# Chunk 0's input product in two column halves, the starting state's parts on GpSimd, and the input weights loaded first

## What was changed

ScalarE's queue issues the load of `wx[0]` ahead of that of the biases. The starting state is split into its three parts by GpSimd, in its own queue. The four input products of chunk 0 take only the columns of steps 0 to 3 ahead of step 0; the columns of steps 4 to 7 are taken one gate at a time, behind the early products that follow the even halves of steps 0 to 3, each after a wait until ScalarE has read the bank for that step.

```diff
@@ gpsimd
+            pool.wait_ge(w_cond, 16)
+            nc.gpsimd.tensor_scalar(h0[:, :], cond[:, :], 2.0 * H_SCALE, None, ALU.mult).then_inc(start_ready, 1)
+            pool.wait_ge(start_ready, 1)
+            nc.gpsimd.tensor_tensor(h0_rest[:, :], h0[:, :], top(h0[:, :]), ALU.subtract).then_inc(start_ready, 1)
+            pool.wait_ge(start_ready, 2)
+            nc.gpsimd.tensor_tensor(h0_low[:, :], h0_rest[:, :], top(h0_rest[:, :]), ALU.subtract).then_inc(start_ready, 1)
@@ tensor
+            def first_x_part(q, part):
+
+                g, at = GATE[q], slice(part * TOK // 2, (part + 1) * TOK // 2)
+                pe.matmul(pre[0][0][:, q].rearrange("d s b -> d (s b)")[:, at], wx[0][:, g * D:(g + 1) * D], x_t[:, 0, at],
+                          start=False, stop=False, skip_group_check=True)
+
             for q in range(4):
-                x_part(0, 0, x_t[:, 0], q)
+                first_x_part(q, 0)
             pe.wait_ge(lstm0_w_ready, 1)
...
                 if half % 2 == 0 and (r.n, half // 2) in EARLY_AT:
                     early_part(EARLY_AT.index((r.n, half // 2)))
+                if r.first and half % 2 == 0 and half < STEPS:
+                    pe.wait_ge(gates_ready[0], half // 2 + 1)
+                    first_x_part(half // 2, 1)
@@ scalar
+            act.dma_start(wx[0][:, :], io["L0_cond_Wx"]).then_inc(w_lstm0_x, 16)
             act.dma_start(bias_cols[:, :, :], io["bias_turned"]).then_inc(w_bias0, 16)
-            act.dma_start(wx[0][:, :], io["L0_cond_Wx"]).then_inc(w_lstm0_x, 16)
@@ vector
-            dve.wait_ge(w_cond, 16)
-            nc.vector.tensor_scalar(h0[:, :], cond[:, :], 2.0 * H_SCALE, None, ALU.mult).then_inc(start_ready, 1)
-            dve.wait_ge(start_ready, 1)
-            nc.vector.tensor_tensor(h0_rest[:, :], h0[:, :], top(h0[:, :]), ALU.subtract).then_inc(start_ready, 1)
-            dve.wait_ge(start_ready, 2)
-            nc.vector.tensor_tensor(h0_low[:, :], h0_rest[:, :], top(h0_rest[:, :]), ALU.subtract).then_inc(start_ready, 1)
```

## What the kernel has to compute

```python
xW = jnp.einsum('ntd,dg->tng', x, Wx) + b
def step(carry, xw_t):
    prev_h, prev_c = carry
    preact = xw_t + prev_h @ Wh
    i, f, o, g = jnp.split(preact, 4, axis=1)
    i, f, o, g = sigmoid(i), sigmoid(f), sigmoid(o), tanh(g)
    next_c = f * prev_c + i * g
    next_h = o * jnp.tanh(next_c)
    return ((next_h, next_c), next_h)
c0 = jnp.zeros_like(h0)
_, hs = jax.lax.scan(step, (h0, c0), xW)
```

## Where the time went without the edit

| what | value |
|---|---|
| time, median of 3 runs (lowest to highest) | 323.14 us (322.90 to 323.85) |
| time of the profiled execution | 323.03 us |
| its span in the profile | 321.2 us |
| busy: TensorE / VectorE / ScalarE / GpSimd | 88% / 82% / 64% / 29% of the span |
| chain that ended last: TensorE / VectorE / ScalarE / DMA | 53% / 30% / 10% / 1% of the span |
| share of its 16 DMA engines busy, 2 to 4 us and 4 to 5 us | 0.93 and 0.99 |
| TensorE clock granted, 0 to 12 us, and 13 to 32 us | 1.00 and 0.50 |

### One profiled run, no edit

One profiled execution on the slowest core, in us unless ns is written; L12 is line 12 of the kernel. 1 busy time (PEld: TensorE's weight loads), 2 busy tenths in 40 slices (PEclk: granted clock), 3 DMA queues, 4 the chain that ended last, 5 costly groups with the idle time before them and its releaser, 6 DMA issues.

```text
span 321.2 us, 14753 instructions
## 1 busy us (share of the span) xinstructions
PE 283.7 (88%) x5730; PEld 252.5 (79%) x5730; DVE 263.9 (82%) x1684; ACT 207.0 (64%) x856; POOL 93.9 (29%) x371
## 2 busy tenths in 40 slices
PE   5798889999999999999999999999999998867543
PEld 5465668888998989898989898989898997745442
DVE  3677778789898989898889898988889898876485
ACT  3545455577777777777777676767677777654441
POOL 2333334232323223232323232323232323121351
PEclk9755585555555555555555555555555555555555
DMA  4550000000000000000000000000000000000000
GB/s 135 149 166 8 2 3 2 4 3 2 11 5 10 3 13 2 12 4 11 3 12 3 3 12 3 11 2 12 3 11 6 10 3 12 3 9 2 10 2 17
DMA packets 7841, 5.62 MB, mean 17 GB/s; under 512 B 3416, under 2 KB 6747, under 8 KB 7771
## 3 DMA queue, kind: packets, MB, share of 16 engines
q1 hardware_dynamic: 7483, 4.41, 4.9%
q10 hardware_dynamic: 288, 0.27, 0.3%
HBM read 3.62 MB, written 1.05 MB: 15 GB/s over the span
## 4 chain that ended last, share of the span: by engine, by line
PE 53%; DVE 30%; ACT 10%; issue 5%; DMA 1%; POOL 0%; ACTq 0%; DVEq 0%
PE pre L550 32%; PE pre L524 9%; DVE mixed L1037 6%; DVE h_high L1050 5%; DVE gates L1044 5%; ACT gates L799 4%; DVE inner L1141 4%; ACT cell_tanh L803 4%; PE ps_d L647 2%; PE ps_d L577 2%; DVE h_now L1055 2%; PE ps_a L565 2%; PE ps_c L583 2%; DVE x_tok L1178 1%; DVE centred L1171 1%
## 5 line engine op out<-in xcount | busy, mean ns | idle before, releaser
L550 PEld LDWEIGHTS pre<-h_high,whb 128*128 128x128 bf16 x3048 | 113.5, 107 | 54.6 <-DVE h_high L1050 46.1
L550 PE MATMUL pre<-h_high,whb 128*128 128x16 f16 x3048 | 126.9, 177 | 27.7 <-DVE h_high L1050 25.2
L431 POOL TENSOR_TENSOR h_low<-h_now,h_high 128x16 f16<-128x16 f32 x256 | 58.2, 227 | 213.7 <-DVE h_now L1055 213.7
L550 PE MATMUL pre<-h_low,whb 128*128 128x16 f16 x2032 | 96.0, 176 | 0.1
L803 ACT ACTIVATE cell_tanh<-gates 128x16 f32<-128x16 f32 x256 | 55.3, 216 | 56.1 <-DVE gates L1044 41.5
L799 ACT ACTIVATE gates<-pre 128x64 f32<-128x64 f32 x256 | 56.8, 222 | 44.3 <-PE pre L550 39.1
L550 PEld LDWEIGHTS pre<-h_low,whb 128*128 128x128 bf16 x2032 | 75.6, 105 | 0.8 <-POOL h_low L431 0.2
L524 PE MATMUL pre<-x_t,wx 128*128 128x128 f32 x200 | 74.2, 481 | 1.7 <-ACT wx L753 1.3
L1037 DVE SCALAR_TENSOR_TENSOR mixed<-gates 128x48 f32<-128x48 f32 x256 | 52.8, 206 | 22.5 <-ACT gates L799 17.7
L1050 DVE TENSOR_TENSOR h_high<-mixed,cell_tanh 128x16 f16<-128x16 f32 x256 | 45.0, 176 | 19.5 <-ACT cell_tanh L803 12.1
L811 ACT ACTIVATE relus<-s,kb,kw 128x128 f32<-128x128 f32 x120 | 57.9, 483 | 0.0
(11 more groups left out here) (172 smaller groups left out, 305.5 us busy)
## 6 DMA issues: line engine op xcount, KB each, us to landing
x_beta<-in_x_tokens SPq DMA_DIRECT2D x4, 256.0 KB, 3.9
x_t<-in_x_turned SPq DMA_DIRECT2D x5, 192.0 KB, 3.6
out_x<-o_tok SPq DMA_DIRECT2D x15, 64.0 KB
wh<-in_L_cond_Wh SPq DMA_DIRECT2D x2, 256.0 KB, 3.0
wx<-in_L_cond_Wx ACTq DMA_DIRECT2D x1, 256.0 KB, 3.4
wx<-in_L_cond_Wx SPq DMA_DIRECT2D x1, 256.0 KB, 3.5
x_t<-in_x_turned SPq DMA_DIRECT2D x1, 64.0 KB, 3.5
beta<-in_L_ffn_norm_beta SPq DMA_DIRECT2D x1, 64.0 KB, 3.3
```

Of the source, the lines that this page charges most:

```text
L431: nc.gpsimd.tensor_tensor(h_low[l][p][:, now], h_now[l][:, :], h_high[l][p][:, now], ALU.subtract).then_inc(part_ready[l][1], 1)
L550: mm = pe.matmul(pre[l][p][:, q, s], whb[l][:, wp, g * D:(g + 1) * D], h_part_of(l, was, part, before), start=False, stop=True, skip_group ...
```

## Measured

New time over old: 1.0019, so close to no change.

The changed kernel took 323.94 us (median of 22 runs, 323.50 to 324.49) against 323.45 us (22 runs, 322.90 to 323.85) for the kernel before. The ratio is 1.0019 with a 95% interval of 1.0013 to 1.0026: slower by 0.13 to 0.26%.

The account below looks back on a forecast made before the run. The prediction took one chain to bound the start: wx's load, its scaling, chunk 0's input product, step 0's product; then the recurrence. Sum: 323.14 - 0.55 + 0.2, about 322.8 us, range 322.0 to 323.5 us.

Parts of the forecast that it names:

- The biases land 0.4 us later, near 3.6 us: At the start: biases, sent second behind 256 KB, land at 3.6 instead of 3.2 us; wh's split ends at 6.4 us.
- The biases may land only behind all of wx, near 4.2 us, for 323.4 us: Strongest opposite case: wh's split ends at 6.9 us, start gain gone, added products stay; no chance of its own given.
- wx lands sooner but is scaled no sooner: At the start: ScalarE loses its 0.45 us of slack before scaling wx, so earlier landing brings no earlier scaling.
- The half product takes 1.1 to 1.3 us: Chunk 0's input product: half the columns of a 2.07 us product removed, ending near 6.3 us if started at 5.11.
- the 0.55 us that the start was to win: First steps: they start about 0.55 us earlier, not the 1 us that wh's split would allow at most.
- The added products cost 0.2 us: Behind the early products: four 64-column products overrun 0.17 us of idle TensorE by 0.1 to 0.15, perhaps another 0.1 later.
- The state's parts on VectorE are off the chain, so moving them gives nothing: At the start: moving the parts to GpSimd frees 0.6 us of VectorE that was not on the chain.
- act in the first 16 us alone: Whole kernel: the change acts only in the first 16 us; what is gained there shifts the rest, through the recurrence.

## Looking back

### Why the prediction missed

The prediction was 322.8 us, faster by a third of a microsecond. Measured was 323.94 us against 323.45: slower by 0.13 to 0.26%, and 0.44 us above the upper end of the range (323.5). Of the 1.14 us between 322.8 and 323.94, 0.31 us is the base: the sum started from 323.14 us, the median of three runs, and 22 runs of the same kernel gave 323.45.

**The main cause is the order of the two loads.** With wx sent first, the biases' 4 KB land at 4.94 instead of 3.19 us, and VectorE's split of wh and ScalarE's write and scaling are both queued behind them. The first input product starts 1.22 us later. With this order alone put back, the changed kernel took 322.86 us; with this order alone changed, the old kernel took 324.71 us; the old kernel as it was took 323.30 us on the same chip. The gain that should have paid for it, half of a 2.07 us product, was 0.10 us.

1. *The biases land 0.4 us later, near 3.6 us.* This is the step that failed first. The mechanism was right, both engines take the biases first, but the term was sized by the later issue alone. It was 1.75 us in the two traces. The packet records show why: the biases' bytes moved from 1.73 to 2.73 us ahead of wx's, and from 3.86 to 4.20 us behind nearly all of them. With the biases sent first, three other traces had them at 3.67 to 3.81 us, and the input product started at 5.11 to 5.20 us all the same, so it is the landing near 5 us that costs, not one near 3.6.
2. *The biases may land only behind all of wx, near 4.2 us, for 323.4 us.* This was the rival and is what happened, at 4.94 us. It was sized too small: wx's packets, sent first, ran until 3.98 us beside those of wh, and the biases' landing was known 0.74 us after their last packet.
3. *wx lands sooner but is scaled no sooner.* It did not even land sooner: 4.5 us both times. Sent 0.43 us earlier, it met wh; wh landed 1.3 us later than before.
4. *The half product takes 1.1 to 1.3 us.* This term failed too: it took 1.97 us against 2.07, so the 0.55 us that the start was to win was 0.1 us at most. The eight float32 weight loads (four products, two loads each) took 1.78 us with 64 columns and with 128, 0.22 us each. The size was estimated by columns, though the weight loads' row, 1.78 of 2.07 us, was in the trace. The Trainium skill, page "TensorE: Matmul & The Clock Gate", section "LDWEIGHTS (loading the stationary operand)", puts a weight load at the weight's columns divided by 1.2, in ns. By that, an estimate for 128 columns is 107 ns; the float32 loads here took twice that, 1.78 / 8 = 0.22 us, and the measurement decides.
5. *The added products cost 0.2 us.* They cost at most 0.05: h_high was 1.11 us behind in step 0 and 1.14 us in step 3, and the old kernel with the state's parts moved, which has no added products, lost 0.04 us over the same steps. (h_high is the part of its state that each step hands to the next.)
6. *The state's parts on VectorE are off the chain, so moving them gives nothing.* At the start that is so. But the old kernel with only this move took 322.98 us, 0.32 us less (interval 0.06 to 0.61), and its trace lacks two stops of VectorE, at 225 and 315 us, as that of the changed kernel does. In the traces of before and after they give back 0.27 and 0.28 us. With three spare operations and their waits put back into VectorE's queue, where nobody reads their results, the changed kernel had both stops again. So the change did not act in the first 16 us alone, as the prediction had it.

Together, from the two traces: +1.22 us (input product starts later) - 0.11 (it ends sooner, and step 0's product no longer waits for the parts) + 0.04 (steps 1 to 3) - 0.55 (two stops fewer) = +0.60 us, the difference of the spans, 321.8 - 321.2. The medians differ by 0.49 us.

The changed kernel with the biases first took 322.86 us, next to the 322.8 that was forecast, but that is luck: the halved product and the state's move gave 0.1 us at the start instead of 0.55, and the rest fits the two stops, which its trace lacks and of which the prediction knew nothing.

### What to carry to other kernels

Before you reorder two loads, look at who waits for the small one: a few KB that two engines need first should go out ahead of hundreds of KB, even if the large load is the one that ends the wait in the trace before. Before you halve a product's columns, compare its weight loads' busy time with its own; where they are nearly equal, half the columns save next to nothing, and the loads are done a second time. And when the start of two traces differs by more than their ends, follow one repeated instruction step by step through both; the places where the distance jumps name the second cause.

### What the runs showed of the hardware

- VectorE stopped at two fixed places late in the program, with no releaser in the trace (0.2 us idle, about 0.27 us lost each time), and whether it did went with what stood ahead in its queue. The stops at 225 and 315 us were there with three operations and three waits near the start of the queue (done by 8.4 us), and not without them, in eight traces of eight. The Trainium skill, page "Runtime: NRT & Kernel Launch", section "Instruction fetch mechanics", says that an engine's instructions are fetched in blocks of 256 while it runs, and that crossing a block's end is mostly hidden. That these stops are such crossings is argued only. All eight traces have an 8 KB packet of an instruction queue near there, at 226.0 and 316.3 us in the kernel before and at 227.0 and 317.0 us in the changed one, with the stop or without it; whose instructions it carried, they do not show.
- The granted clock alone did not tell how fast TensorE worked, nor how long the kernel took. Over the whole span it is 0.530 in the trace of before and 0.577 in that of the changed kernel, but the kernel before took 323.06 us (3 runs) at 0.530 and 323.31 us (24 runs) near 0.575 in one set of runs, and 323.42 us (4) and 323.20 us (9) in the other, so that is not what made the changed kernel slower. Between 13 and 16 us the record says 0.50 (the 1.2 GHz level) for the kernel before and 1.00 (2.4 GHz) for the changed one. Yet the pair of 256-column products took 1.20 us in both, at 13.79 us and at 12.95 us, while a pair of before at 9.64 us, also at 1.00, took 0.68 us. TensorE had been at work since 5.1 us then, with short gaps. The steps kept their spacing all the same (distance of the two kernels 1.12 us in step 1, 1.15 us in step 2), since these products ended ahead of the state they would have delayed.
- One and the same 4 KB load, sent first, landed at 3.19, 3.67, 3.78 and 3.81 us in four traces, and sent second at 4.94, 5.19 and 5.23 us in three. Such a spread is as large as some of the effects here, so a single trace doesn't settle them. Of the 0.62 us between the first four, 0.09 us reached the input product (5.11 to 5.20 us), since with the earliest of them ScalarE still had to wait for wx, which landed at 4.51 us.
